# Experts chosen chunk by chunk in phase one, the token list summed beside the scans, and one Gelu event a chunk

### What is the reference?

```python
xn = _layernorm(x)                                   # the input of both branches
# attention branch: a second norm n = norm(xn) * w + b, then
delta = softplus(proj_dt @ dt_proj_w + dt_proj_b);  A = -exp(A_log)
def step(h, inp):                                    # over 2048 positions
    dt, b, xt, c = inp
    h = exp(dt[..., None] * A) * h + dt[..., None] * b[:, None, :] * xt[..., None]
    return h, einsum('bdn,bn->bd', h, c)
s = einsum('bld,od->blo', y + xn * D_param, out_proj_w)
# expert branch
aff = sigmoid(xn @ wa);  topk_p, topk_i = top_k(aff, 2);  topk_p /= sum(topk_p)
expert(t) = (gelu(t @ g + gb) * (t @ w1 + b1)) @ w2 + b2
f = xn + shared experts + sum over the two chosen experts of topk_p * expert(xn)
out = x + s * silu(f)
```

### Which lines change?

- The experts of a chunk are chosen on VectorE between that chunk's other work in phase one (`choose`), with tiles of 4 x 16 values in place of 32 x 16.
- The token list is no longer summed ahead of the scans: its 64 matmuls are a turn of the expert bank (`list`), four to a slot, in the first chunk. The one-hot operands are made by eight operations of VectorE in place of 66, and multiplied by the token number on ScalarE (32 operations) and GpSimd (2).
- Each chunk's turns come from a table: one for the first chunk, one for the six in the middle, one for the last. Ten blocks share one Gelu event (`RING` = 11 buffers in place of 5), behind a chunk's fifth `rgate`: the last five of the chunk before and the first five of this one. The last chunk has a second event. All blocks pass `hid` and `rdown` within the scans: none in the first chunk, 20 in the last.
- The copy of an expert's result out of the bank (`yo`) moves from VectorE to ScalarE. The gathers take their indices from the token list without a copy of them.
- The constants are loaded in two parts, x ahead of them.
- Phase four has three buffers of f, s and gathered rows in place of two, unrolled; the last chunk's f and s stay on the chip and it is finished by 128 tokens; loads of x, f and rows of the first chunks start before the scans end.

The diff, cut to its core:

```diff
+RING = BPC + 1
+BY_DVE = ("up", "sdown", "list")
+SIZE = {..., "skip": 1, "gelu": 0, "list": TOPK * TILES}
+# (gap, dense, turn): slots left free ahead of it, pieces to a slot
+FIRST = [(0, 4, "list"), (1, 1, "w"), (6, 1, "tok", 0), (2, 1, "rgate", 0), ...]
+USUAL = [
+    (0, 1, "tok", 0), (0, 1, "rgate", 0), (0, 1, "hid", 0), (1, 1, "rdown", 0), (1, 1, "y"), (0, 1, "tok", 1),
...
+    (0, 1, "hid", 4), (0, 1, "rdown", 4), (0, 1, "gate", 1, 1), (1, 1, "tok", 5), (5, 1, "gelu", 0),
...
+class Plan:
+    def __init__(self, table):
...
+        for gap, dense, *turn in table:
...
+            if kind == "gelu":
+                q, place = divmod(latest[0] * 4 + latest[1] - 1 + gap, 4)
+                self.act.setdefault((q, place + 1), []).append(turn)
+                product = max(product, (q + 1, 0))
+                continue
+            at = free + gap
+            for k in range(SIZE[kind]):
+                self.pe.setdefault(at + k // dense, []).append((turn, k))
...
+plans = [Plan(FIRST)] + [usual] * (CHUNKS - 2) + [final]
 def turns(c):
     if c == CHUNKS:
-        return [("y",)] + [(kind, 0, j) for j in range(NB) for kind in ("hid", "rdown")]
+        return [("y",)]
 # sync
+            sp.dma_start(x_b[0], x_v[0]).then_inc(x_in[0], 16)
             for dst, src in consts:
                 sp.dma_start(dst[:], src).then_inc(const_in, 16)
+            sp.dma_start(x_b[1], x_v[1]).then_inc(x_in[1], 16)
+            for dst, src in later_consts:
+                sp.dma_start(dst[:], src).then_inc(later_in, 16)
 # gpsimd
-                pool.tensor_copy(idx[:], tok_sb[:, bass.ds(v, 1)]).then_inc(idx_done, 1)
-                wait_alone(pool, idx_done, v + 1)
-                pool.indirect_dma_start(xg[:], None, xn_dram, bass.IndirectOffsetOnAxis(idx[:, 0:1], 0))\
+                pool.indirect_dma_start(xg[:], None, xn_dram, bass.IndirectOffsetOnAxis(tok_sb[:, v:v + 1], 0))\
                     .then_inc(xg_in, 16)
+            for i in range(2, 4):
+                pool.wait_ge(col_done, i + 1)
+                at = slice((i - 2) * HT, (i - 1) * HT)
+                pool.tensor_tensor(cols_at[i], cols_at[i], tokid_sb[:, at].unsqueeze(2).to_broadcast([P, HT, COLS]),
+                                   ALU.mult).then_inc(col_tok_pool, 1)
 # scalar
+            for i in range(2):
+                act.wait_ge(col_done, i + 1)
+                for t in range(HT):
+                    op = act.activation(cols_at[i][:, t, :], cols_at[i][:, t, :], ACT.Copy,
+                                        scale=tokid_sb[:, i * HT + t:i * HT + t + 1])
+                op.then_inc(col_tok_act, 1)
+                elif kind == "rdown":
+                    act.wait_ge(yo_out, block_of(turn, c) * 16 + HEAD)
+                    act.activation(yo[:], ffn[:], ACT.Copy).then_inc(bank_freed, 1)
-            def gelu(c, h):
-                act.wait_ge(bank_freed, ORD[c, ("rgate", h, NB - 1)] + 1)
-                act.activation(gu[:, :, 0:F], gu[:, :, 0:F], ACT.Gelu).then_inc(gelu_done, 1)
-                if h == 0:
+            def gelu(c, turn):
+                done = [t for t in plans[c].order[:plans[c].order.index(turn)] if t[0] in ("rgate", "gate")][-1]
+                act.wait_ge(bank_freed, ORD[c, done] + 1)
+                for a, b in PIECES[c, turn]:
+                    act.activation(gu[:, a:b, 0:F], gu[:, a:b, 0:F], ACT.Gelu).then_inc(gelu_done, 1)
+                if GELU_OF[c] == turn:
                     act.activation(hid[:].rearrange("p a b c -> p (a b c)"), ..., ACT.Gelu).then_inc(shared_gelu, 1)
 # vector
+            def choose(c):
+                at = slice(c * TS, (c + 1) * TS)
+                dve.wait_ge(p1_act, c * 3 + 4)
+                src = aff[:, at, :]
+                link(dve.tensor_scalar(src, src, 1.0, None, ALU.add))
+                link(dve.reciprocal(src, src))
+                for j in range(TOPK):
+                    link(dve.tensor_reduce(top[:, j, at], src, AX, ALU.max))
+                    link(dve.tensor_tensor(eq4, src, over_e(top[:, j, at], TS), ALU.is_equal))
...
+            norms(0, 0)
+            norms(1, 1)
+            keep_c(0)
+            choose(0)
+            for c in range(CHUNKS - 2):
+                norms(c + 2, c % 2)
+                deltas(c, c % 2)
+                keep_c(c + 1)
+                choose(c + 1)
+            deltas(CHUNKS - 2, 0)
+            choose(CHUNKS - 1)
...
+            deltas(CHUNKS - 1, 1)
...
+            for what, done, wide, dst in ((1, col_done, COLS, cols_at), (0, row_done, P, row_at)):
+                for j in range(TOPK):
+                    for half in range(2):
+                        at = slice(half * HT, (half + 1) * HT)
+                        dve.tensor_tensor(dst[j * 2 + half], iota_sb[:, 0:wide].unsqueeze(1).to_broadcast([P, HT, wide]),
+                                          part_f[:, what, j, at].unsqueeze(2).to_broadcast([P, HT, wide]), ALU.is_equal)\
+                            .then_inc(done, 1)
-                if kind == "rdown":
-                    dve.wait_ge(yo_out, block_of(turn, c) * 16 + HEAD)
-                    dve.tensor_copy(yo[:], ffn[:]).then_inc(bank_freed, 1)
+                if kind == "list":
+                    dve.tensor_copy(tok_sb[:], ffn[:, 0:COLS]).then_inc(bank_freed, 1)
 # tensor
+                elif kind == "list":
+                    i, t = divmod(k, HT)
...
+                    op = pe.matmul(ffn[:, 0:COLS], row_at[i][:, t, :], cols_at[i][:, t, :], start=(k == 0), stop=last)
 # phase four, vector
+            weigh(0)
+            for c in range(LAST):
+                weigh(c + 1)
+                finish(c)
```

More of the change, by code:

```diff
@@ L75 @@
[L75 to L83, removed]
+LAST = CHUNKS - 1
+RING = BPC + 1
+BY_DVE = ("up", "sdown", "list")
+SIZE = {"y": 1, "w": 1, "hid": 1, "rdown": FT, "tok": 1, "rgate": 1 + G, "s": G, "gate": G, "up": G, "sdown": 1 + SH * FT,
+        "skip": 1, "gelu": 0, "list": TOPK * TILES}
+FIRST = [
+    (0, 4, "list"), (1, 1, "w"),
+    (6, 1, "tok", 0), (2, 1, "rgate", 0), (1, 1, "tok", 1), (2, 1, "rgate", 1), (2, 1, "tok", 2), (1, 1, "rgate", 2),
+    (2, 1, "tok", 3), (2, 1, "rgate", 3), (1, 1, "gate", 0, 0), (2, 1, "gate", 0, 1), (2, 1, "tok", 4),
+    (1, 2, "rgate", 4), (0, 1, "skip", 1), (2, 1, "gate", 1, 0), (2, 1, "gate", 1, 1), (1, 1, "tok", 5),
+    (5, 1, "gelu", 0), (2, 1, "up", 0, 0), (2, 1, "rgate", 5), (1, 1, "tok", 6), (2, 1, "up", 0, 1),
+    (2, 1, "up", 1, 0), (1, 4, "up", 1, 1), (2, 1, "rgate", 6), (2, 1, "sdown", 0), (1, 1, "tok", 7),
+    (2, 1, "rgate", 7), (2, 1, "sdown", 1), (0, 1, "skip", 2), (1, 1, "tok", 8), (2, 1, "rgate", 8),
+    (2, 1, "tok", 9), (1, 1, "rgate", 9), (0, 1, "skip", 3), (2, 1, "sdown", 2), (1, 1, "sdown", 3),
+]
@@ new lines @@
+class Plan:
+    def __init__(self, table):
+        self.order, self.end = [], {}
+        self.pe, self.act, self.dve, self.pool, self.sp = {}, {}, {}, {}, {}
+        free, latest, product = 0, (0, 1), (0, 0)
+        for gap, dense, *turn in table:
+            turn = tuple(turn)
+            kind = turn[0]
+            self.order.append(turn)
+            if kind == "gelu":
+                q, place = divmod(latest[0] * 4 + latest[1] - 1 + gap, 4)
+                assert q < NS
+                self.act.setdefault((q, place + 1), []).append(turn)
[4 more added lines that the diff above has]
+                self.pe.setdefault(at + k // dense, []).append((turn, k))
+            last = self.end[turn] = at + (SIZE[kind] - 1) // dense
+            free = last + 1
+            q, j = divmod(last, 3)
+            place = ((q, 2), (q, 3), (q + 1, 1))[j]
+            if kind in BY_DVE:
+                self.dve.setdefault((q, j + 2), []).append(turn)
+            elif kind != "skip":
+                self.act.setdefault(place, []).append(turn)
+                latest = max(latest, place)
+            if kind == "hid":
+                self.pool.setdefault(max(product, (1, 0)), []).append(turn)
+                product = (q + 1, 0)
+            if kind in ("tok", "list"):
+                self.pool.setdefault((q + 1, 1), []).append(turn)
+            if kind == "rdown":
+                self.sp.setdefault(q + 1, []).append(("wd", *turn))
+                self.sp.setdefault(q + 2, []).append(("yo", *turn))
+            if kind == "rgate" or kind in ("gate", "up") and turn[2] == FT - 1:
+                self.sp.setdefault(q + 1, []).append(turn)
+        assert free <= NS * 3
+        if ("list",) in self.end:
+            q = self.end[("list",)] // 3
+            later = (q + 1, "xT"), (q + 2, "xn")
+        else:
+            q = self.end[("y",)] // 3
+            later = (2, "f"), (q + 1, "xT"), (9, "xn"), (self.end["s", TS - 1] // 3 + 2, "s")
+        for at, what in later:
+            self.sp.setdefault(at, []).append((what,))
@@ L99 @@
         ORD[c, turn] = len(ORD)
-HIDDEN = {block_of(t, c): rank for (c, t), rank in ORD.items() if t[0] == "hid"}
[L102 to L131, removed]
```

(174 more changed lines are left out.)

392 lines of the change are left out of this document (151 added, 241 removed).

### Where does the old version spend its time?

How to read it: one execution, slowest core, us unless ns; L and a number is a source line. 1 busy time by engine, 2 the same in 40 slices (tenths; PEclk the granted TensorE clock), 3 DMA queues, 4 the chain that set the end, 5 groups by cost and what they waited for, 6 DMA issues and landing times.

```text
span 3514.4 us, 54895 instructions
## 1 busy us (share of the span) xinstructions
PE 3018.5 (86%) x18212; PEld 2191.7 (62%) x18212; DVE 3110.4 (89%) x3117; ACT 2722.7 (77%) x4698; POOL 2637.7 (75%) x1380
## 2 busy tenths in 40 slices
PE   6947889898999999898989899989999898989810
PEld 4636666676666666666667666667666666766500
DVE  4767999998989999998999899999999899989635
ACT  4826888888878888888888888888888888888611
POOL 1107888788878888887888787988888788878443
PEclk9968999999999999999999999999999999999965
DMA  5633233433334333433344333433443334433378
GB/s 187 254 138 109 85 102 118 138 126 113 114 123 133 118 110 113 161 115 110 116 138 129 114 109 126 142 115 108 126 144 111 112 117 139 132 114 98 107 275 304
DMA packets 190905, 469.66 MB, mean 134 GB/s; under 512 B 19776, under 2 KB 20288, under 8 KB 186407
## 3 DMA queue, kind: packets, MB, share of 16 engines
q1 hardware_dynamic: 179111, 428.49, 37.3%
q0 software_dynamic: 11520, 37.76, 3.4%
HBM read 385.42 MB, written 80.75 MB: 133 GB/s over the span
## 4 chain that ended last, share of the span: by engine, by line
PE 48%; DVE 26%; issue 14%; ACT 6%; DMA 4%; POOL 1%; DVEq 1%; SPq 0%; POOLq 0%; ACTq 0%
DVE h L1028 19%; PE hT L1235 11%; PE FP L1189 8%; PE hT L1241 6%; PE hT L1257 3%; PE FP L1241 3%; DVE yacc L1038 3%; PE FP L1209 3%; ACT ch L780 2%; PE hT L1114 2%; PE FP L1203 2%; PE FP L1187 2%; PE FP L1216 1%; PE FP L1198 1%; DMA out<-s_sb 1%
## 5 line engine op out<-in xcount | busy, mean ns | idle before, releaser
L594 POOL TENSOR_TENSOR dbx<-spl,bbc 128x1024 f32<-128x1024 f32 x1024 | 2400.6, 2363 | 435.5 <-DVE h L1028 422.8
L1028 DVE TENSOR_TENSOR_SCAN h<-dA,state,dbx 128x512 f32<-128x512 f32 x2048 | 2478.3, 1263 | 121.1 <-ACT dA L774 59.6
L774 ACT ACTIVATE dA<-sp,A 128x512 f32<-128x512 f32 x2048 | 1406.9, 688 | 295.2 <-DVE h L1028 286.0
L780 ACT ACTIVATE ch<-hT,cc 128x512 f32<-128x512 f32 x1536 | 1039.4, 677 | 173.1 <-PE hT L1235 86.7
L1235 PE MATMUL hT<-eye_sb,h 128*128 128x128 f32 x6144 | 953.4, 279 | 94.6 <-ACT ch L780 88.2
L1235 PEld LDWEIGHTS hT<-eye_sb,h 128*128 128x128 f32 x6144 | 729.4, 143 | 316.3 <-ACT ch L780 254.2
L1241 PEld LDWEIGHTS hT<-eye_sb,ch 128*128 128x128 f32 x4096 | 476.3, 143 | 338.4 <-issue 185.7
L1241 PE MATMUL hT<-eye_sb,ch 128*128 128x128 f32 x4096 | 574.2, 278 | 66.3 <-ACT ch L780 64.4
L1038 DVE SCALAR_TENSOR_TENSOR yacc<-hT,cc,yacc 128x512 f32<-128x512 f32 x504 | 370.4, 735 | 52.3 <-PE hT L1235 52.3
L1257 PE MATMUL hT<-eye_sb,h 128*128 128x128 f32 x2048 | 345.7, 280 | 23.4 <-DVE h L1028 19.7
L1189 PE MATMUL FP<-wgu,xgT 128*128 128x512 f32 x640 | 318.4, 600 | 0.0
(11 more groups left out here) (191 smaller groups left out, 2052.7 us busy)
## 6 DMA issues: line engine op xcount, KB each, us to landing
bbc<-bt_scratch SPq DMA_DIRECT2D x512, 256.0 KB, 3.8
wgu<-in_ew SPq DMA_DIRECT2D x160, 512.0 KB, 3.8
wd<-in_ew SPq DMA_DIRECT2D x80, 512.0 KB, 3.9
y_scratch<-yo SPq DMA_DIRECT2D x80, 256.0 KB, 4.6
sw<-in_ew SPq DMA_DIRECT2D x32, 512.0 KB, 3.5
h<-in_x SPq DMA_DIRECT2D x8, 1024.0 KB, 9.6
spl<-u_scratch SPq DMA_DIRECT2D x32, 256.0 KB, 3.8
sp<-d_scratch SPq DMA_DIRECT2D x32, 256.0 KB, 4.0
```

Source lines behind the costliest of these rows:

```text
L594: pool.tensor_tensor(dbx[:, k % 2, at, :], spl[:, at, :], bbc[:, k, :].unsqueeze(1).to_broadcast([P, 2, T]), ALU.mult).then_inc(dbx_done, 1)
L774: act.activation(dA[g % 2][:], sp[:, g, :], ACT.Exp, scale=A[:, g, n % NS:n % NS + 1])\
L780: act.activation(ch[:, s - 1, :], hT[0 if s == 3 else s - 1][:], ACT.Copy, scale=cc[:, c * TS + s, q:q + 1]).then_inc(ch_done, 1)
L1028: dve.tensor_tensor_scan(h[:, n % 2, g, :], dA[g % 2][:], dbx[:, n % 2, g, :], state[:, g, begin:begin + 1], ALU.mult, ALU.add).then_inc(s ...
```

### How fast was the old version?

| What | us |
|---|---|
| median of 3 runs (lowest to highest) | 3513.77 (3510.4 to 3517.83) |
| the profiled execution's own time | 3516.33 |
| its span | 3514.4 |
| VectorE busy | 3110.4 (89%) |
| TensorE busy | 3018.5 (86%) |
| ScalarE busy | 2722.7 (77%) |
| GpSimd busy | 2637.7 (75%) |
| the 2048 scans (L1028), busy | 2478.3 |
| idle of VectorE right before scans | 121.1 |

### Did it help?

Run time went down by 3.4%.

The changed kernel takes 3394.35 us (median of 4 runs, 3389.73 to 3396.19), the kernel before 3514.85 us beside it; the ratio is 0.9656, with a 95% interval of 0.9639 to 0.9673. The profiled execution took 3395.43 us, its span is 3393.6 us.

The account below looks back on a forecast made before the run. It took VectorE to pace the scans, a serial VectorE and TensorE chain to bound the start, and transfers the tail. Gains of 50 + 8 + 55 + 55 = 168 us gave 3346 us, between 3295 and 3400 us.

Parts of the forecast that it names:

- Way to the first scan: Before the first scan: choosing by chunk, list in the scans and fewer one-hot operations save about 50 us, loading x first 8.
- The scans (phase two): In phase two, moving yo copies off VectorE and dropping table loads saves half of 97 + 18 us: 55 us.
- 97 us of copies and waiting: On VectorE in phase two: the 80 yo copies, 53 us of work and 44 us of waiting ahead of it, fall away.
- 18 us of table loads: On ScalarE in phase two: nine Gelu events in place of 16 remove 14 table loads of 1.28 us, 18 us.
- The 20 down projections of the last chunk: In the last chunk: 20 expert blocks pass their down projection instead of ten; named without a size.
- Tail: Behind the last scan: transfer-bound, 45 MB in about 123 us plus 15 us, in place of 196 us: 55 us gained.
- The rival: In the scans: ScalarE delays decays and C products, 512 steps grow 0.35 us each, ending at 3530 us; slower had chance 0.03.

### Why was the prediction right in direction and 48 us too low?

The forecast was 3346 us, between 3295 and 3400 us; 3394.35 us lies 6 us inside that. Part of this is luck: the scans gave 52 us less than was counted on, and the tail happened to give 16 us more.

The main cause of the 120.8 us is that work was taken out of the two stretches in which no scan ran. The way to the first scan became 47.2 us shorter and the tail behind the last scan 70.8 us shorter; the scans between them, 3022 of 3394 us, kept their length to within 3 us. For half of the tail this is shown by a run: with the last five expert blocks put back behind the last scan alone, the kernel took 3422.19 us in place of 3394.35, the tail 36.0 us more and the last chunk 7.1 us less. The other half of the tail and the parts of the way to the first scan were read from the traces and not undone one by one.

- **Way to the first scan.** It was predicted that about 58 us fall away, 50 by choice, list and one-hot operands and 8 by loading x first; 47.2 us did. With x loaded ahead of the constants, the statistics of the first chunk started 7.5 us earlier (10.22 against 17.74 us), as forecast. From the last product of phase one to the first scan, 76.5 us became 21.0. But that last product itself ended at 214.9 us instead of 206.6: in VectorE's order the ranking and the positions stand ahead of it, and what was hidden from one side was seen on the other. The term was right in kind and 11 us too large.
- **The scans (phase two): here the step failed.** It was predicted that VectorE sets the pace, and that taking 97 us of copies and waiting off it and 18 us of table loads off ScalarE brings half of that, 55 us. Phase two became 2.8 us shorter. Three things were wrong in it.
  - Most of the 44 us of waiting ahead of the copies of expert results (`yo`) was not in phase two. The waits of VectorE between first and last scan of the kernel before (in total us, times, longest us) have 5.1 us of it, so 39 us were the five copies in the tail, and were counted there a second time:

```profile
DVE h L1028 <- ACT dA L774: 59.6, 44, 3.4
DVE yacc L1038 <- PE hT L1235: 49.1, 132, 4.7
...
DVE yo L1003 <- PE FP L1198: 5.1, 5, 1.1
```

  - VectorE's work alone does not set the pace. With the copies put back on VectorE alone the kernel took 3417.27 us, 22.9 us more than with them on ScalarE, for 54 us of work, where half of 97 us was counted on. The rest came back as waits: VectorE waited 97.5 us for TensorE ahead of adding up the products by C (`yacc`), against 61.0 us with the copies back, and 87.7 us for the decays against 76.4. The chain of waits, with 57% for TensorE and 17% for VectorE, points to the round from scan over transpose and product by C back to the next transposes as what paces the steps; no run shows that by itself. The 18 us of table loads were right before they were halved: with 16 Gelu events in place of nine the kernel took 14.3 us more by the medians, and the first seven chunks 18.4 us more in the traces, 2.0 to 2.6 us an event, near its two table loads of 1.28 us. In the trace the load starts 0.02 us behind the end of the last decay and the Gelu 0.01 us behind the load. The Trainium skill, page "ScalarE: Activation LUTs", section "What ACT_TABLE_LOAD costs", has 1283 ns for a load and a drain of about 1380 ns with each. An estimate from these two figures of the page is 5.3 us an event. The trace agrees with the 1283 ns; it has no gap of 1.38 us beside the load, and the measurement decides.
    The rows, from ScalarE's timeline of the changed kernel (start us, us, engine, line and operation):

```profile
2289.24 0.68 ACT L856 ACTIVATE dA<-sp,A 128x512 f32<-128x512 f32 x1
2289.94 1.28 ACT L831 ACT_TABLE_LOAD   x1
2291.23 2.34 ACT L831 ACTIVATE gu<-gu 128x2560 f32<-128x2560 f32 x1
```

  - The 20 down projections of the last chunk were only named, and given no price. That chunk's stretch took 405.5 us against 367.2, which ate 38.3 of the 41.1 us that the other seven had gained. With the last chunk's weight loads for down projections left out it took 386.4 us; with ten of its 20 blocks left out 388.2 us; with both 386.7 us. So 17 to 19 us come from loading weights into one buffer, about 4 us a load, twice as often as in a usual chunk, and the ten blocks' own work costs nothing beside that; TensorE's waits for these weights are 12.1 us in the trace. The other half was not tested; the traces put it on the order of turns in that chunk, with idle times of VectorE of up to 6.9 us.
- **Tail.** 55 us were predicted, 70.8 us measured. About 36 us of it are the five blocks, as undoing them alone showed. From the first gather of expert rows (at 3363.2 and 3263.2 us) to the end, 151.2 us before became 130.4 us. Of these 21 us most is rate: 46.4 MB at 307 GB/s before, 44.7 MB at 343 GB/s after. That the third buffer and the earlier loads made the difference was not tested by a run. The remaining 14 us lie between the last scan and the first gather: with five blocks there it took 39.4 us, and the kernel before took 53.5 us with five blocks. The forecast had 45 MB behind the last scan at the 366 GB/s of one stretch and 15 us of start and end, 138 us; measured were 46.0 MB at a mean of 343 GB/s, 134 us. The term was too small by 16 us: 9 us because the old tail was counted from 3318 us while its last scan ended at 3309.7, 4 us because 134 us are left and not 138, and 3 us by rounding down.
- **The rival.** The forecast named as the way to the other side that each of the 512 steps grows by 0.35 us. In the first seven chunks a step became 0.09 us shorter (41.1 us over 448 steps); in the last it grew by 0.6 us, half of it by the weight loads, which the rival did not name. Its sum was wrong too: 512 steps of 0.35 us are 179 us, which with a tail that gains nothing ends near 3580 us and not at 3530.

Sum of the errors: 11 us in the start and 52 us in phase two, less 16 us in the tail, which makes the 47 us between the forecast of 168 us and the measured 120.8 us.

### What carries over to other kernels?

Before the idle time of a group is counted as a gain in one stage, ask the trace for that group in that stage alone: here 39 of 44 us lay in another. In this pipeline, whose four engines are all 78% busy or more, 54 us of work moved from VectorE to ScalarE returned 23 us. Work moved out of a stretch in which no scan runs into the scans returned most of its time: five expert blocks saved 36 us in the tail and cost 7 us in the last chunk. Where a plan packs twice as many blocks into one chunk, look first at the loads of their weights: here they cost 17 to 19 us, and the work of the blocks 0.3 us. A second buffer for them is the next thing to try; no run here had one.

### What did the runs show of the hardware?

- Ten more blocks in a chunk, with 20 transposes and 40 matmul instructions of 128x512 (0.43 us each), changed the chunk by 0.3 us once no weights were loaded for them, although TensorE is shown busy 371 of 408 us in the changed kernel's last chunk. Here a shown busy share of 91% was not a full TensorE.
- A Gelu event stops the scans for about 6 us (5.9 and 6.5 us in these two), and TensorE, left idle by it, comes back at a lower granted clock: 0.82 in the 6 us of an event in a usual chunk and 0.50, which is 1.2 GHz, in the 3 us behind it, in which TensorE was busy throughout; 0.66 in the 7 us of an event in the last chunk. Over the whole chunks it was 0.99 and 0.96. The windows, of the changed kernel:

```profile
2293.00:2299.00 6.00, 1.05 (x6) 0.82 (x7) 1.02 (x1) 5.97 (x7) 1.15 (x2) 0.82 0.05 19
2299.00:2302.00 3.00, 3.00 (x16) 3.00 (x15) 2.63 (x4) 2.22 (x6) 2.37 (x1) 0.50 0.00 0
...
3008.00:3015.00 7.00, 3.12 (x4) 1.51 (x5) 0.55 (x1) 6.97 (x8) 2.02 (x2) 0.66 0.19 66
```

- The 128 list matmul instructions took 27.58 us ahead of the scans, at a granted clock of 0.50 (1.2 GHz), behind 42 us in which TensorE was busy 3.6 us; in the first steps of the scans they took 14.6 us, all but the first eight at a clock of 1.00 (2.4 GHz). The windows, of the kernel before and then of the changed one:

```profile
249.00:276.00 27.00, 27.00 (x128) 27.00 (x128) 15.07 (x48) 0.00 (x0) 0.00 (x0) 0.50 0.00 1
...
245.90:255.00 9.10, 9.10 (x86) 9.10 (x85) 8.03 (x7) 6.86 (x12) 9.10 (x5) 1.00 0.25 60
```
